# The expert input moved into the attention's cycles, causal masks in quarters, a third bank pair in the last gates, and two ring jobs read by ScalarE

**Profiler page.** How to read it: one execution, slowest core, us unless ns; L and a number is a source line. 1 busy time by engine, 2 the same in 40 slices (tenths; PEclk the granted TensorE clock), 3 DMA queues, 4 the chain that set the end, 5 groups by cost and what they waited for, 6 DMA issues and landing times. The chain is left out here.

```text
span 1644.8 us, 44833 instructions
## 1 busy us (share of the span) xinstructions
PE 1362.5 (83%) x18054; PEld 674.3 (41%) x18054; DVE 1292.2 (79%) x4158; ACT 909.2 (55%) x1702; POOL 512.5 (31%) x955
## 2 busy tenths in 40 slices
PE   4689999999899988989999999998544766777657
PEld 3323333334333333333343333333223555566656
DVE  1388887786897788789776876883489999999986
ACT  2137777667767766766776676777341322333213
POOL 3314334544544644444442243223300000000000
PEclk9569999899999999999999999999776766777668
DMA  5434114112201320220141023110000000000000
GB/s 152 144 124 145 56 35 145 37 51 85 93 31 37 132 66 30 88 88 31 39 137 59 31 88 98 49 31 1 1 1 3 3 10 10 10 10 3 11 10 16
DMA packets 76461, 90.16 MB, mean 55 GB/s; under 512 B 9165, under 2 KB 56598, under 8 KB 75806
## 3 DMA queue, kind: packets, MB, share of 16 engines
q1 hardware_dynamic: 71786, 84.86, 16.2%
q10 hardware_dynamic: 4468, 2.43, 0.5%
HBM read 46.62 MB, written 39.86 MB: 53 GB/s over the span
## 5 line engine op out<-in xcount | busy, mean ns | idle before, releaser
L1120 ACT ACTIVATE probs<-psum 128x512 f32<-128x512 f32 x1152 | 613.6, 603 | 231.0 <-PE psum L1366 229.6
L957 DVE TENSOR_REDUCE neg_two<-psum 128x2 f32<-128x1024 f32 (+3 forms) x480 | 499.6, 1078 | 104.8 <-PE psum L1327 100.5
L1366 PE MATMUL psum<-qop,kop 112*128 112x512 bf16 (+7 forms) x1536 | 367.4, 334 | 29.1 <-ACT probs L1120 27.7
L880 POOL TENSOR_SCALAR_AFFINE_SELECT probs<-probs 128x256 f32<-128x256 f32 (+1 forms) x640 | 228.5, 364 | 346.1 <-ACT probs L1120 329.0
L1386 PE MATMUL psum<-probs,vop 128*32 128x512 f32 (+3 forms) x3072 | 316.4, 507 | 10.5 <-ACT out_sb L1127 4.5
L957 DVE TENSOR_REDUCE neg_max<-psum 128x2 f32<-128x768 f32 (+3 forms) x224 | 194.7, 914 | 99.5 <-PE psum L1327 98.5
L1327 PE MATMUL psum<-kop,qop 48*128 48x512 bf16 (+3 forms) x1536 | 233.6, 343 | 4.8 <-DVE neg_two L957 2.6
L1366 PEld LDWEIGHTS psum<-qop,kop 112*128 112x128 bf16 (+1 forms) x1536 | 110.7, 98 | 247.6 <-ACT probs L1120 132.1
L2174 PE MATMUL psum<-x_wts,x_hot_a 64*64 64x16 f16 x7168 | 99.6, 194 | 104.5 <-issue 86.6
L1315 PE MATMUL psum<-mask_a,ident 128*128 128x128 bf16 x1024 | 115.4, 227 | 31.6 <-DMA kop<-k_products 12.5
L2174 PEld LDWEIGHTS psum<-x_wts,x_hot_a 64*64 64x64 f16 x7168 | 93.9, 144 | 112.8 <-issue 93.2
(11 more groups left out here) (234 smaller groups left out, 1654.2 us busy)
## 6 DMA issues: line engine op xcount, KB each, us to landing
q_products<-p_parts SPq DMA_DIRECT2D x28, 384.0 KB, 3.4
k_products<-p_parts SPq DMA_DIRECT2D x28, 384.0 KB, 3.7
qop<-q_products SPq DMA_DIRECT2D x64, 144.0 KB
kop<-k_products SPq DMA_DIRECT2D x62, 144.0 KB
qop<-q_products SPq DMA_DIRECT2D x64, 96.0 KB
kop<-k_products SPq DMA_DIRECT2D x62, 96.0 KB
q_products<-p_parts SPq DMA_DIRECT2D x14, 256.0 KB, 3.1
k_products<-p_parts SPq DMA_DIRECT2D x14, 256.0 KB, 3.9
```

What stands on the lines that cost most here:

```text
L880: nc.gpsimd.affine_select(out=block_of, in_=block_of, compare_op=ALU.is_ge, fill=0.0, base=0, pattern=[[0, block_of.shape[1]], [1, P]], ch ...
L957: ins = nc.vector.tensor_reduce(dst, ring_pair(job)[:, :, at:at + len(pairs) * w] .rearrange("p b (i k) -> p b i k", k=w), AX.X, ALU.max, ...
L1120: nc.scalar.activation(probs[:, n % PBUF, :], score[n % SCORES], ACT.Exp, scale=float(DH) ** -0.5).then_inc(exped, 1)
L1366: last = nc.tensor.matmul(score[n % SCORES][:, at:at + wide], kop[quad % OPS][rows, place(h), key * P:(key + 1) * P], qop[quad % OPS][rows ...
```

**Old kernel.**

| | before |
|---|---|
| time, median of 3 runs (lowest to highest) | 1651.45 us (1647.2 to 1656.64) |
| the profiled execution: its own time, its span | 1646.62 us, 1644.8 us |
| TensorE matmul, busy in the span | 1362.5 us (83%) |
| VectorE, busy | 1292.2 us (79%) |
| ScalarE, busy | 909.2 us (55%) |
| GpSimd, busy | 512.5 us (31%) |
| mask matmuls, L1315 | 1024 matmuls |
| exponentials, L1120 | 613.6 us busy, idle before them 231.0 us |
| reciprocal of the turned outputs, L992 | 32, idle before them 75.4 us |

**Computes.**

```python
h = layernorm(x) * (1 + ca) + sa          # ca, sa, ga, cb, sb, gb: per batch, from silu(c) @ wmod
x = x + ga * attention(h)                 # causal softmax over 1024 keys, 16 heads; layer 1 with rotary embedding
h = layernorm(x) * (1 + cb) + sb
x = x + gb * ffn(h)                       # layer 0: fp6-quantized linear; layer 1: the experts
# experts, on h as (4 * 1024, 128):
mu, var = mean(h, axis=0), mean((h - mu) ** 2, axis=0)
xn = (h - mu) * rsqrt(var + 1e-5) * gamma + beta
s, i = top_k(einsum('pbnhd,hkpd->pbnhk', xn @ w_q.T, keys), 8)     # 8 heads, two sides of 32 keys
scores, idx = top_k(sums of the two sides' best, 8)
out = einsum(gelu(h . key_in[idx]) * softmax(scores), key_out[idx])
```

**Change tried.** Four parts. (1) `expert_input` is gone: its statistics, normalisation, turning and sums are jobs in the cycles of `blocks`, six of eight chunks ready before the last update of X; the last quad's output is turned in two halves, the first ahead of the end. (2) A mask is four matmuls on quarters of TensorE's array, 128 or 64 columns wide, in place of two on the whole array of 128 columns each. (3) Turned outputs and turned maxima are copied out of the ring by ScalarE; VectorE then divides in SBUF, behind its maxima of that cycle. (4) The last chunk's rounds go over three bank pairs.

```diff
-BY_ACT = ("x", "q", "k", "v", "linear_turn", "linear", "y_turn", "y")
+BY_ACT = ("x", "q", "k", "v", "linear_turn", "linear", "y_turn", "y", "h", "max", "out", "out_first")
+FIRST_OUT = CYCLES - 4
+LAST_OUT = ((CYCLES - 3, CYCLES - 2, CYCLES), (CYCLES + OUT_CYCLE + 1, CYCLES + OUT_CYCLE + 2, CYCLES + OUT_CYCLE + 3))
+H_READY = CHUNKS * (B - 1)
+H_STATS, H_ROOT, H_NORM = CYCLES - 11, CYCLES - 6, CYCLES - 5
+H_TURN = {CYCLES + OUT_CYCLE + c: c for c in range(H_READY + 2)}
...
# mask, TensorE; mask_a is now 128 x 192
-                            for parity in range(2):
-                                nc.tensor.matmul(ring(job, parity)[:, x:x + P], k.ident16[:, :], k.mask_a[:, :],
-                                                 start=first, stop=False, skip_group_check=True)
+                            for late in range(2):
+                                queries = slice(late * HALF, (late + 1) * HALF)
+                                for parity in range(2):
+                                    rows = slice(HALF, P) if late != parity else slice(0, HALF)
+                                    shift = rows.start - queries.start
+                                    keys = slice(late * HALF, P)
+                                    nc.tensor.matmul(ring(job, parity)[queries, x + keys.start:x + keys.stop],
+                                                     k.ident16[rows, rows],
+                                                     k.mask_a[rows, keys.start + shift:keys.stop + shift],
+                                                     start=first, stop=False, skip_group_check=True)
...
# ScalarE, in place of VectorE's copy_max and of the reads of PSUM in divide
+                def take_max(quad):
...
+                    nc.scalar.activation(max_t[:, :], ring(job, 0)[0:MAXROWS, 0:P // 2].bitcast(BF16),
+                                         ACT.Copy).then_inc(ring_act, 1)
+                def take_output(view, quad, at):
+                    s, g = quad // NG, quad % NG
+                    nc.scalar.activation(recip[:, quad % 2, at, :], view[:, :, :, DH], ACT.Copy)
+                    dst = Y[s % 2][:, at, g * QH * DH:(g + 1) * QH * DH]
+                    nc.scalar.activation(dst.rearrange("p n (h c) -> p n h c", c=DH), view[:, :, :, 0:DH],
+                                         ACT.Copy).then_inc(ring_act, 1)
...
# VectorE: divide moved behind the cycle's two maxima, on SBUF
-                    nc.vector.reciprocal(recip[:, quad % 2, :, :], view[:, :, :, DH]).then_inc(rcp, 1)
+                    dve.wait_ge(ring_act, read_count("out_first" if quad == QUADS - 1 and part == 0 else "out", quad))
+                    over = recip[:, quad % 2, at, :]
+                    nc.vector.reciprocal(over, over).then_inc(rcp, 1)
...
# VectorE, the expert input in the cycles and behind them
+                    if cycle == H_STATS:
+                        h_stats(0, H_READY, 1)
...
+                    if H_NORM <= cycle < H_NORM + H_READY // 2:
+                        for c in range(2 * (cycle - H_NORM), 2 * (cycle - H_NORM) + 2):
+                            h_normalise(c, 1)
+                    if cycle == CYCLES + OUT_CYCLE:
+                        h_stats(H_READY, H_READY + 1, 2)
+                for c in range(H_EARLY):
+                    h_sums(c)
+                h_stats(H_READY + 1, NCH, 3)
+                for c in range(H_READY, NCH):
+                    h_normalise(c, c - H_READY + 2)
+                for c in range(H_EARLY, NCH):
+                    ins = h_sums(c)
+                link(ins)
+                h_affine()
...
# TensorE and ScalarE, a chunk turned and taken in each cycle of H_TURN
+                    for j in range(R):
+                        last = nc.tensor.transpose(ring(job, 0)[:, j * P:(j + 1) * P], h_in[c][:, j, :], k.ident[:, :])
...
+                    nc.scalar.activation(h3_t[:, h_cols(c)], ring(job, 0), ACT.Identity, bias=bias_c,
+                                         scale=scale_c).then_inc(ring_act, 1)
...
# the last chunk's rounds
+    LAST_SUMS = (SUM_BANKS[0], ACT_BANKS[0], Y_BANK)
-    LAST_Y = ((Y_BANK, 1), (SUM_BANKS[2], SUM_BANKS[3] - SUM_BANKS[2]))
+    LAST_Y = ((SUM_BANKS[2], SUM_BANKS[3] - SUM_BANKS[2]), (Y_BANK, 1))
-            first = ACT_BANKS[0] if r % 2 else SUM_BANKS[0]
+            first = LAST_SUMS[r % 3]
+                        elif r == 2:
+                            pe.wait_ge(yg_ready, LAST_W)
                         else:
-                            pe.wait_ge(low_taken, r - 1)
+                            pe.wait_ge(low_taken, r - 2)
```

More of the change, by code:

```diff
@@ L377, in out_steps @@
     for b in range(B):
-        base = PHASE * (B + b + 1) + OUT_AT if b + 1 < B else CYCLES + OUT_CYCLE + 1
+        base = PHASE * (B + b + 1) + OUT_AT
         for u in range(CHUNKS):
-            step = cycle - base - OUT_STEP * u
-            if 0 <= step <= O_ADD:
-                yield b, u, step
+            for step in (O_TURN, O_MUL, O_ADD):
+                if cycle == (base + OUT_STEP * u + step if b + 1 < B else LAST_OUT[u][step]):
+                    yield b, u, step
 def ring_jobs(cycle):
@@ L410, in ring_jobs @@
         yield "out", quad - 1
+    if cycle == FIRST_OUT:
+        yield "out_first", QUADS - 1
+    if cycle in H_TURN:
+        yield "h", H_TURN[cycle]
     ahead, pair = (cycle + LEAD) // NU, (cycle + LEAD) % NU
@@ L479, in moments @@
                                    op0=ALU.mult, op1=ALU.add).then_inc(var_ready, 1)
[L482 to L501, removed]
 class Chain:
@@ L559, in blocks @@
         ht = sb("p_ht", [P, CH])
-        both = [sb(f"p_both{w}", [P, 2, CH]) for w in range(2)]
+        h3_t = k.h3_t
+        both = [h3_t[:, 2 * T + 2 * CH * w:2 * T + 2 * CH * (w + 1)].rearrange("p (i x) -> p i x", i=2)
+                for w in range(2)]
         parts = [sb(f"p_parts{w}", [P, PARTS, CH], BF16) for w in range(2)]
-        trig = sb("p_trig", [P, 2, T])
+        trig = h3_t[:, 0:2 * T].rearrange("p (i x) -> p i x", i=2)
         val = sb("l_val", [P, R, C])
@@ L888, in add_output @@
                         pool.wait_ge(k.mod_in, 16 * MOD_LOADS)
-                    pool.wait_ge(ring_dve, read_count("out", quad))
+                    pool.wait_ge(y_ready, quad + 1)
                     y = Y[s % 2][:, :, chans]
@@ L894, in add_output, with h_root @@
                     nc.gpsimd.tensor_tensor(x, x, y, ALU.add).then_inc(x_added, 1)
+                def h_root(first, last, count):
+                    at = slice(R * first, R * last)
+                    pool.wait_ge(h_var, count)
+                    nc.gpsimd.tensor_tensor(k.rstd[:, at], k.tmp[:, 0, at], k.half[:, at], ALU.pow).then_inc(h_rstd, 1)
                 for cycle in range(FIRST, LAST):
                     quad, c = cycle // NU, cycle % NU
+                    if cycle == H_ROOT:
+                        h_root(0, H_READY, 1)
                     for s, u, step in project_steps(cycle):
@@ L944, in _ @@
                             clear(QH * cycle + h)
+                    if cycle == H_LAST:
+                        for c in range(H_READY, NCH):
+                            h_root(c, c + 1, c - H_READY + 2)
+                pool.wait_ge(bn_var, 1)
+                nc.gpsimd.tensor_tensor(work[:, 1:2], work[:, 0:1], k.half[:, 0:1], ALU.pow).then_inc(bn_root, 1)
             @block.vector
@@ new lines, in h_stats, with h_normalise, h_sums @@
+                def h_stats(first, last, count):
+                    at = slice(R * first, R * last)
+                    dve.wait_ge(y_added, last)
+                    link(tile_stats(nc, k, range(R * first, R * last)))
+                    tile_moments(nc, k, link, at, h_var)
+                def h_normalise(c, count):
+                    dve.wait_ge(h_rstd, count)
+                    normalise(nc, dve, k, h_in[c], R * c).then_inc(h_norm, 1)
+                def h_sums(c):
+                    dve.wait_ge(ring_act, read_count("h", c))
+                    return nc.vector.bn_stats(bn[:, c, :], h3_t[:, h_cols(c)])
@@ new lines, in h_affine @@
+                def h_affine():
+                    affine = k.affine
+                    link(nc.vector.bn_aggr(mv[:, :], bn[:, :, :]))
+                    nc.vector.tensor_scalar(work[:, 0:1], mv[:, 1:2], EPS, None, ALU.add).then_inc(bn_var, 1)
+                    dve.wait_ge(bn_root, 1)
+                    link(nc.vector.tensor_tensor(affine[:, 0:1], work[:, 1:2], k.bn_w[:, 0:1], ALU.mult))
+                    link(nc.vector.tensor_tensor(work[:, 2:3], mv[:, 0:1], affine[:, 0:1], ALU.mult))
+                    nc.vector.tensor_tensor(affine[:, 1:2], k.bn_w[:, 1:2], work[:, 2:3], ALU.subtract)
@@ new lines, in divide @@
+                def divide(quad, part):
+                    s, g = quad // NG, quad % NG
+                    at = tiles(part) if quad == QUADS - 1 else slice(0, TB)
+                    count = quad + 1 + (part if quad == QUADS - 1 else 0)
```

(89 more changed lines are left out.)

98 lines of the change are left out of this document (57 added, 41 removed).

**Outcome.** Change in run time: -0.62%.

| | before | after |
|---|---|---|
| time, median (lowest to highest) | 1651.45 us (1647.2 to 1656.64) | 1641.79 us (1638.39 to 1643.47) |
| ratio, with its 95% interval | | 0.9938 [0.9919, 0.9956] |
| the profiled execution: its own time, its span | 1646.62, 1644.8 us | 1638.39, 1636.7 us |

The change makes the kernel 0.6% faster, some 10 us where 43 were predicted. 1641.79 lies above the range of 1585 to 1631.

What follows compares the result with a forecast made beforehand. TensorE was taken to set the pace in the attention, busy 182 of 200 us. Gains of 20 + 3 + 18 + 2 = 43 us were to bring 1651.45 to 1608 us, range 1585 to 1631.

Steps and rivals of the forecast that it cites:

- Masks in quarters: In the attention, side-by-side quarters save 0.05 us per mask pair, 27 us of TensorE's time, 20 reaching the end.
- Ring reads by ScalarE: In the attention, VectorE no longer waits for turned outputs; ScalarE's 0.9 us per quad mostly overlaps scores; 3 us gained.
- Expert input: From last update of X to first expert activation, 28 us become 11; with earlier output turning, 18 us gained.
- Last gates: In the last eight gate rounds VectorE idles 3.2 us between them; a third bank pair returns about 2 us.
- The strongest other side: Serial quarters and ScalarE's copies add 45 us to the attention, eating the tail's 20: 1676 us; chance of slower 0.04.

**Why the prediction was right in direction and wrong in size.**

The main cause of the small gain, 10 us of the 43 forecast: the moved expert input is worth about 20 us, where 18 were predicted, but about half of it was given back when ScalarE took the turned outputs, and the 20 us of the masks never came. With masks and ring reads put back as before, the rest of the change measured 1632.03 us, 0.9872 [0.983, 0.9914] of the kernel before; with the turned outputs alone put back on VectorE 1628.38 us, 0.9866 [0.983, 0.9903]; the whole change measured 1641.79 us, 0.9938 [0.9919, 0.9956]. The last interval is apart from both others, from the first of them by little. In what follows a quad is four heads of one batch and layer, nine cycles of the attention, and a form is a tile of raw scores whose row maxima VectorE takes.

- **Masks in quarters, 20 us predicted: nothing gained.** This is the step that failed first. The prediction took 0.05 us off each of 512 mask pairs, which is 25.6 us and not the 27 it wrote, and let 20 of them reach the end. The four quarters do run side by side, and a second mask ahead of the same form costs 0.056 us instead of 0.113. But the sum left out that scores and forms use TensorE's array in other shapes: the first quarter mask costs 0.17 us, where a first whole mask cost 0.11, and its weights load only 0.53 us after the scores began, where the whole mask's load at 0.22, while the scores run. A form with one mask became slower (0.71 us from score to form, from 0.65), with two it stayed (0.77). In the runs, going back to whole-array masks changed the time by less than can be measured. The second half of the step, that three quarters of TensorE's time saved reach the end, was too generous as well: with no mask matmuls at all the kernel took 1622.06 us, only 20 us below the changed kernel, though masks hold TensorE for 2.1 us in each of 32 quads, 66 us in all. A quad without projections shrank by 1.31 of its 2.1 us, most quads with projections (at the same clock in both traces) by 0.1 to 0.9. TensorE is busy 91% of the stretch read before (182 of 200 us), and still a part of what is taken from it turns into waits for the other engines; and its mean granted clock was lower without the masks, 0.875 to 0.880 in four runs against 0.883 to 0.887.
- **Ring reads by ScalarE, a net 3 us gain predicted: 7 to 12 us lost.** By the ratios, putting all of these reads back on VectorE is worth (0.9938 - 0.9888) x 1652 = 8 us with masks in quarters and (0.9913 - 0.9872) x 1652 = 7 us with whole masks, and the turned outputs alone (0.9938 - 0.9866) x 1652 = 12 us; the three are not told apart, but the last is told from zero. Both sentences of the step failed. "VectorE no longer waits for turned outputs before its maxima": it did not lose time there, since it had to wait for the next form anyway, and the division of 0.8 us lay in that wait. Now it waits idle for the form and divides behind its maxima. TensorE then waits for a bank pair in one place (1.20 us, 0.44 when the division stands first again), but the quads around that wait are as long with it as without it. "Mostly while TensorE makes the next scores": ScalarE's two copies took 0.20 and 0.38 us, but right ahead of four exponentials, which started 0.14 us later, and a quad without projections takes 28.01 us, where it takes 27.87 with the turned outputs back on VectorE. It is the turned outputs that cost: the kernel that leaves the turned maxima with ScalarE is no slower than the one that takes both back.
- **Expert input, 18 us predicted: right.** From the last update of X to the first expert activation 10.4 us remain of 28.1, where 11 were forecast. With the earlier half of the last output the tail from the last exponential on went from 38.0 to 17.8 us. Some of it returns in the last quad, which the prediction did not count: the new jobs among its exponentials make it 26.3 us long instead of 23.75.
- **Last gates, 2 us predicted: 0.7 to 1.7 us shown**, the rounds taking 15.7 us before and 14.0 to 15.0 in the seven traces with the third bank pair (14.2 in the changed kernel's).
- **The strongest other side** had the quarters running one after another and 45 us added to the attention. They run side by side, and no net cost of them can be told. But it was right that ScalarE's copies ahead of the exponentials work against the tail's gain, and the attention's end did move back by 16 us in the profiled execution.

The kernel with masks and ring reads as before gains 20.5 us in the tail and some 2 in the experts and loses 2.4 in the last quad: 20 us, against 20.4 measured between the medians. Its profiled execution is only 12.6 us shorter than that of the kernel before (1634.0 against 1646.62), since other quads took longer in it; in quad 10 it is 35.4 us instead of 30.4, at a granted clock of 0.83 instead of 1.00.

The clock also stands in the 16 us by which the attention ends later in the changed kernel's profile. Of these, 4.7 lie in the 24 of quads 1 to 30 in which TensorE ran equally long at the lower clock in both profiles, 2.6 in the last quad, and 0.9 ahead of the first. The other 8.0 lie in seven quads in which that time differs, 12.9 us longer in all at 1.2 GHz in the changed kernel by the clock that its trace records. So the 16 us are not all a cost of the ring reads: with the turned outputs alone back on VectorE, the quads with equal clock differ by 4.0 us in sum, and the rest of the 7 to 12 us is not placed. Executions of one kernel differ the same way: that of 1643.48 us had a mean granted clock of 0.886 and that of 1659.85 us one of 0.881, both of the kernel before.

Open: whether the change itself brings on some of the time at the lower clock, by the waits that it adds to TensorE, or whether that is chance; each kernel has one profile. By the medians it is not settled how the cost of the turned outputs divides between ScalarE's copies and VectorE's order, since with the division first the kernel took 1637.43 us, between the two, with an interval that overlaps both; the quads with equal clock speak for the copies. The third bank pair and the split of the last output were not undone alone.

**What to carry to other kernels.**

Before work is moved off an engine, look at what ended the idle time right behind it: work that fills an engine's wait for another cost nothing there, and did cost ahead of the exponentials that a third engine waits for. Price a matmul on part of the array with the changes of shape on either side, not by its columns: here only the second of two in a row came at half price. And a run that leaves the suspected cost out altogether gives the ceiling: here 20 us for all masks, which bounds what cheaper masks can bring to this kernel. Last, before two profiles are compared stretch by stretch, set the granted clock of each stretch beside its length: here half of a delay of 16 us lay in quads where it differed.

**What the runs showed of the hardware.**

- A matmul on quarters of the array behind a pair on 75 rows and 128 columns starts 0.54 us after that pair began, and its weights load at 0.53; the whole-array mask starts at 0.44 us, its weights loading at 0.22, while the pair runs. A first mask so costs 0.17 us in quarters and 0.11 whole, a second one 0.056 and 0.113.
- Behind the first 60 us of the attention TensorE's granted clock falls to half (1.2 GHz) for 3 to 10 us at a time, and a pair of score matmuls then takes 1.03 us instead of 0.61. With the masks left out, TensorE had less to do and a lower mean clock over the execution (0.875 to 0.880 against 0.883 to 0.887).
- ScalarE took 0.20 us for 128x32 and 0.38 us for 128x256 elements out of PSUM with strides, where VectorE took 0.36 and 0.42 us for the reciprocal and the product that read the same data.
